# The last two value products of an attention block, issued behind the next block's first scores

## The chip, the cores and the metric

One Trainium2 chip, all 8 cores. Each core computes one of the 8 sequences of the batch, with the same weights and no exchange between cores. The metric is the device time in microseconds of the slowest core.

## The reference

A pre-norm transformer layer on x of 8 x 2048 x 1024: attention with 16 heads of 64, then a feed-forward part with ternary weights and hidden width 4096.

```python
x = x + attn(layernorm(x))     # softmax(q k^T / 8) v, then @ wo.T + bo
h = silu(ln @ w1.T * s1) * (ln @ w2.T * s2)        # ln = layernorm(x)
h = gelu(h @ h1.T * sh1)
h = gelu(h @ h2.T * sh2)
x = x + (h @ w3.T * s3)
```

## The kernel before

One core holds its sequence of 2048 tokens. The stages follow one another: layernorm, attention, output projection, second layernorm, feed-forward part. TensorE, ScalarE (ACT), VectorE (DVE) and the two DMA queues each run their own list of instructions, written out by hand and tied by counting semaphores. Each engine takes its list strictly in order.

**The attention stage** is a list of 32 blocks `I`, `ILIST` (L335): 8 head pairs `j` times 4 quarters `qq` of the 2048 queries (512 each). A block goes through its keys in 16 chunks `c` of 128 keys. For one chunk of one block:

- `emit_scores(t, I, c)` (L423): two matmuls (one for each head of the pair) into `ps_sc`, which has two halves that alternate by `c % 2`. Before them TensorE waits until the exponential two chunks earlier has read its half (L427 to L429). The chunks are counted on through the blocks, so chunk 0 waits for chunk 14 of the block before, and chunk 1 for its chunk 15.
- ACT takes one exponential over 128 x 1024 (L724) from `ps_sc` into one of four slots of `pbuf`.
- `emit_att(t, I, c)` (L441): two matmuls that multiply these probabilities with the values and accumulate, over the 16 chunks, into `ps_aE` and `ps_aO`. It waits for the exponential of its chunk (L443). There is one `ps_aE` and one `ps_aO` for all blocks, so chunk 0 of a block also waits (L445) until DVE has copied the sums of the block before out of them.

I call these the score, the exponential and the value product of a chunk.

When the 16th value product of a block is done, DVE copies the result out: two copies of one row (the softmax denominators, L701 to L703), then two copies of 64 rows into `q_sb` (L704 to L710). The last one raises `s_dcp`, for which value product 0 of the next block waits.

Between the chunks TensorE also works for the next head pair (the table `side`, L616 to L633). These side items all use one PSUM tile, `ps_x`, and wait until DVE has read its previous content (`pe_use_slot`). They are issued ahead of the score of their chunk:

- `qq` 0: four projections (`emit_proj`, 16 matmuls each) at chunks 0, 4, 8, 12, each followed by a DVE instruction (L471) that empties `ps_x`. For the first head pair there are also 16 chunks of values, and the projections sit at 2, 6, 10, 14.
- `qq` 1 and 2: two small norm products (`emit_norm`, 2 matmuls) at chunks 1 and 3. Behind each of them DVE does a maximum over 1024 values (L507), and the product at chunk 3 waits for the first of these.
- `qq` 3: one small broadcast (`emit_crep_T`) at chunk 1.
- The last head pair has no side items.

On DVE the side work of a block stands ahead of the result copies of that block, and the copies stand ahead of the side work of the next block. ACT loads a table at its first instruction of each head pair.

Of the kernel before, what the change touches and what calls it, by code (L numbers as in the profile page):

```python
# [16 lines left out]
TC = S // 128  # L17
# [40 lines left out]
def build_nc():  # L58
# [95 lines left out]
    with es:  # L154
# [34 lines left out]
        def vop(v, meth, *a, **kw):  # L189
            v.wait_ge(s_v, n["v"])  # L190
            getattr(v, meth)(*a, **kw).then_inc(s_v, 1)
            n["v"] += 1
            return n["v"]
# [142 lines left out]
        NI = len(ILIST)  # L336
# [31 lines left out]
        with (  # L368
# [54 lines left out]
            def emit_scores(t, I, c):  # L423
                j, qq = ILIST[I]
                if c == 0:
                    t.wait_ge(s_qk, j + 1)
                wv_ = exp0 + I * TC + c - 1  # L427
                if wv_ > 0:
                    t.wait_ge(s_exp, wv_)  # L429
                bufo = (c % 2) * 1024  # L430
                ins = None
                for hh in range(2):
                    p0 = hh * 64
                    ins = t.matmul(  # L434
                        ps_sc[:, bufo + hh * TQ: bufo + (hh + 1) * TQ],
                        k_sb[p0:p0 + 64, j * S + c * 128: j * S + (c + 1) * 128],
                        q_sb[p0:p0 + 64, j * S + qq * TQ: j * S + (qq + 1) * TQ],
                        start=True, stop=True)
                ins.then_inc(s_scx, 1)
# [25 lines left out]
            with nc.Block() as blk:  # L465
# [134 lines left out]
                for j in range(NPAIR):  # L600
# [10 lines left out]
                    for qq in range(4):  # L611
                        I = I0 + qq

                        @blk.tensor
                        def _(t, j=j, qq=qq, I=I, jn=jn, have_next=have_next):
                            side = {}  # L616
                            if qq == 0 and have_next:
                                ppos = (2, 6, 10, 14) if j == 0 else (0, 4, 8, 12)
                                for gi, (w, hh) in enumerate(
                                        (("q", 0), ("q", 1), ("k", 0), ("k", 1))):  # L620
                                    side.setdefault(ppos[gi], []).append(
                                        ("proj", jn, w, hh))
                                if j == 0:
                                    for c in range(TC):
                                        side.setdefault(c, []).insert(0, ("v", c))
                            elif qq == 1 and have_next:
                                side[1] = [("qn", jn, 0)]
                                side[3] = [("qn", jn, 1)]
                            elif qq == 2 and have_next:
                                side[1] = [("kn", jn, 0)]  # L630
                                side[3] = [("kn", jn, 1)]
                            elif qq == 3 and have_next:
                                side[1] = [("cr", jn)]  # L633
                            for c in range(TC):
                                for item in side.get(c, ()):
                                    kind = item[0]
                                    if kind == "v":
                                        emit_vchunk(t, item[1])
                                    elif kind == "proj":
                                        emit_proj(t, item[1], item[2], item[3])  # L640
                                    elif kind == "qn":
                                        qn_pe[(item[1], item[2])] = emit_norm(
                                            t, item[1], item[2], s2q_val[item[1]])
                                    elif kind == "kn":
                                        kn_pe[(item[1], item[2])] = emit_norm(
                                            t, item[1], item[2], s2k_val[item[1]])
                                        if item[2] == 1:
                                            pe_knrm[item[1]] = n["pe"]
                                    else:
                                        emit_crep_T(t, item[1])  # L650
                                emit_scores(t, I, c)
                                if c >= 2:
                                    emit_att(t, I, c - 2)
                            emit_att(t, I, TC - 2)
                            emit_att(t, I, TC - 1)

                        @blk.vector
                        def _(v, j=j, qq=qq, I=I, jn=jn, have_next=have_next):
                            if qq == 0:
                                if j == 0:  # L660
                                    ppos = {2: ("q", 0), 6: ("q", 1),
                                            10: ("k", 0), 14: ("k", 1)}
                                    for c in range(TC):
                                        v.wait_ge(s_pe, vch_pe[c])
                                        v.wait_ge(s_v, n["v"])
                                        v.tensor_add(  # L666
                                            vt3[:, c * 16:(c + 1) * 16, 0:64],
                                            ps_x[:].rearrange("p (h e) -> p h e", e=64),
                                            bvrep_sb.rearrange("p (h e) -> p h e", e=64)
                                        ).then_inc(s_xe, 1)  # L670
                                        xu["xe"] += 1
                                        v.wait_ge(s_xe, xu["xe"])
                                        if c >= 1:
                                            v.wait_ge(s_vt, c)
                                        v.wait_ge(s_v, n["v"])
                                        v.tensor_copy(
                                            fence_vt,
                                            vt_sb[0:1, c * 16 * 65: c * 16 * 65 + 1]
                                        ).then_inc(s_vt, 1)
                                        if c in ppos:  # L680
                                            w, hh = ppos[c]
                                            emit_evac_one(v, jn, w, hh)
                                elif have_next:
                                    for w, hh in (("q", 0), ("q", 1),
                                                  ("k", 0), ("k", 1)):
                                        emit_evac_one(v, jn, w, hh)
                                if have_next:
                                    emit_qk_tail(v, jn)
                            elif qq == 1 and have_next:
                                c_qn_V(v, jn)  # L690
                            elif qq == 2 and have_next:
                                c_kn_V(v, jn)
                            elif qq == 3 and have_next:
                                emit_cneg_V(v, jn)
                            jj, qqq = ILIST[I]
                            v.wait_ge(s_att, att0 + (I + 1) * TC)
                            for kk, ps_a in ((2 * I, ps_aE), (2 * I + 1, ps_aO)):
                                if kk >= 2:
                                    v.wait_ge(sdd[kk % 2], 16 * (kk // 2))
                                dtmp_vals[kk] = vop(  # L700
                                    v, "tensor_copy",  # L701
                                    dtmp[64:65, (kk % 2) * 1024:(kk % 2) * 1024 + TQ],
                                    ps_a[64:65, :])  # L703
                            vop(v, "tensor_copy",  # L704
                                q_sb[0:64, jj * S + qqq * TQ: jj * S + (qqq + 1) * TQ],
                                ps_aE[0:64, :])
                            v.wait_ge(s_v, n["v"])
                            v.tensor_copy(  # L708
                                q_sb[64:128, jj * S + qqq * TQ: jj * S + (qqq + 1) * TQ],
                                ps_aO[0:64, :]).then_inc(s_dcp, 1)  # L710
                            n["dcp"] += 1
# [450 lines left out]
```

## Time and profile before

| | us |
|---|---|
| median of 2 runs | 3873.7 (3871.3 to 3876.1) |
| the profiled execution | 3873.9 |
| span of its slowest core (core 7) | 3872.4 |
| spans of the 8 cores | 3859.9 to 3872.4 |
| TensorE busy in it | 3384.3 |
| ACT busy | 805.4 |
| DVE busy | 479.1 |

All rows below are of core 7, in microseconds from the start of its span. The attention stage runs from about 227 to 1050 us, and the feed-forward part takes most of the rest. PE is TensorE's matmuls, PEld its weight loads.

### The profile page before, as it was taken

What the parts mean: (1) busy time and instruction counts of PE and PEld (TensorE: products, weight loads), DVE (VectorE), ACT (ScalarE), POOL (GpSimd) and SP (SyncE); (2) the same over time, 40 slices, a digit from 0 to 9 for tenths busy, and PEclk for the clock granted to TensorE, in tenths of its full rate; (3) what the DMA queues carried; (4) which work ended last, traced back from release to release, by engine and by line L of the source; (5) the groups of instructions that cost most, each with busy time, mean ns of one, the idle gap of its engine ahead of it and who ended that gap; (6) DMA issues with size and microseconds to landing.
All of it is one profiled execution on the core that took longest, in us unless ns stands there. A gap on an engine that the chain in (4) does not pass through costs nothing.

```text
span 3872.4 us, 35633 instructions; the slowest of 8 cores (3859.9 to 3872.4 us)
## 1 busy us (share of the span) xinstructions
PE 3384.3 (87%) x14708; PEld 1384.1 (36%) x14708; DVE 479.1 (12%) x453; ACT 805.4 (21%) x741; POOL 151.3 (4%) x290
## 2 busy tenths in 40 slices
PE   2378888888696588899999999998889999999999
PEld 0122222222131233344444444443334444444444
DVE  0522222222222303100000000000210000000000
ACT  1015777777601120000000000002000000000000
POOL 0000000000000011000000000001100000000000
PEclk9599899999868799999999999999999999999999
DMA  6000000001013244444444444454444444444445
GB/s 153 0 1 1 1 1 1 1 1 23 1 61 118 33 63 63 71 77 77 77 77 75 77 76 77 98 128 60 63 75 77 77 77 77 73 77 76 77 73 143
DMA packets 49614, 237.47 MB, mean 61 GB/s; under 512 B 7777, under 2 KB 7842, under 8 KB 28338
## 3 DMA queue, kind: packets, MB, share of 16 engines
q0 software_dynamic: 40176, 193.04, 29.8%
q1 hardware_dynamic: 9282, 42.15, 3.1%
q8 instruction: 122, 2.00, 0.2%
q14 instruction: 34, 0.28, 0.0%
HBM read 411.19 MB, written 16.78 MB: 111 GB/s over the span
## 4 chain that ended last, share of the span: by engine, by line
PE 59%; DMA 5%; issue 1%; ACT 1%; DVE 0%; POOLq 0%; ACTq 0%; DVEq 0%
PE ps_f L1018 59%; DMA wb<-w 5%; ACT hbufA L1038 1%; DMA wb<-h 0%; DVE hbufB L1054 0%; DVE ostg L1065 0%; ACT hbufB L1038 0%; POOLq L988 0%; ACTq L1034 0%; DVEq L1052 0%; DVEq L1051 0%; DVEq L1064 0%; DVEq L1062 0%
## 5 line engine op out<-in xcount | busy, mean ns | idle before, releaser
L1018 PE MATMUL ps_f<-hbufB,wb 128*128 128x512 bf16 x5120 | 1109.7, 380 | 16.3 <-DMA wb<-h 13.4
L1018 PE MATMUL ps_f<-hbufA,wb 128*128 128x512 bf16 x4096 | 884.4, 379 | 2.9 <-ACT hbufA L1038 2.9
L1018 PEld LDWEIGHTS ps_f<-hbufB,wb 128*128 128x128 bf16 x5120 | 501.6, 98 | 624.4 <-issue 23.5
L724 ACT ACTIVATE pbuf<-ps_sc,cneg 128x1024 bf16<-128x1024 f32 x512 | 531.0, 1130 | 237.9 <-PE ps_sc L434 237.5
L1018 PEld LDWEIGHTS ps_f<-hbufA,wb 128*128 128x128 bf16 x4096 | 400.6, 98 | 486.7 <-issue 3.9
L1018 PE MATMUL ps_f<-act_bf,wb 128*128 128x512 bf16 x2048 | 456.5, 380 | 129.2 <-DMA wb<-w 61.8
L1018 PEld LDWEIGHTS ps_f<-act_bf,wb 128*128 128x128 bf16 x2048 | 194.5, 98 | 392.3 <-issue 175.2
L1065 DVE SCALAR_TENSOR_TENSOR ostg<-ps_f,s_sb,x2rb 128x1024 f32<-128x1024 f32 x16 | 20.5, 1284 | 1993.0 <-PE ps_f L1018 1993.0
L454 PE MATMUL ps_aE<-pbuf,vt_sb 128*65 128x512 bf16 x512 | 218.7, 427 | 47.7 <-DVE q_sb L708 32.2
L434 PE MATMUL ps_sc<-q_sb,k_sb 64*128 64x512 bf16 x1024 | 211.5, 408 | 48.8 <-ACT pbuf L724 34.8
L1038 ACT ACTIVATE hbufB<-ps_f,sh_sb 128x1024 bf16<-128x1024 f32 x64 | 71.4, 1116 | 815.9 <-PE ps_f L1018 815.9
L1038 ACT ACTIVATE hbufA<-ps_f,sh_sb 128x1024 bf16<-128x1024 f32 x64 | 71.4, 1116 | 784.7 <-PE ps_f L1018 784.7
L454 PE MATMUL ps_aO<-pbuf,vt_sb 128*65 128x512 bf16 x512 | 208.6, 407 | 0.0
L434 PEld LDWEIGHTS ps_sc<-q_sb,k_sb 64*128 64x128 bf16 x1024 | 57.4, 94 | 284.6 <-issue 284.4
L1054 DVE SCALAR_TENSOR_TENSOR hbufB<-ps_f,s_sb,hbufA 128x1024 bf16<-128x1024 f32 x64 | 82.2, 1284 | 466.5 <-PE ps_f L1018 466.5
L989 POOL DMA_DIRECT2D wb<-h x128 | 67.6, 528 | 1684.0 <-PE ps_f L1018 1652.0
L454 PEld LDWEIGHTS ps_aE<-pbuf,vt_sb 128*65 128x65 bf16 x512 | 56.7, 111 | 191.1 <-issue 191.0
L1038 ACT ACTIVATE hbufA<-ps_f,s_sb 128x1024 bf16<-128x1024 f32 x64 | 71.4, 1116 | 193.0 <-PE ps_f L1018 193.0
L1038 ACT ACT_TABLE_LOAD x4 | 5.1, 1283 | 497.9 <-PE ps_f L1018 497.9
L989 POOL DMA_DIRECT2D wb<-w x142 | 74.9, 528 | 811.2 <-PE ps_f L1018 811.2
L229 PE MATMUL ps_sxa<-xbuf,onescol_sb 128*1 128x512 f32 x64 | 30.8, 626 | 71.8 <-PEq L296 71.8
L398 PE MATMUL ps_x<-act_bf,wqld 128*128 128x512 bf16 x256 | 66.2, 418 | 6.6 <-DVE vt_sb L666 3.1
(93 smaller groups left out, 992.9 us busy)
## 6 DMA issues: line engine op xcount, KB each, us to landing
wb<-h POOLq DMA_DIRECT2D x128, 1024.0 KB, 8.5
wb<-w POOLq DMA_DIRECT2D x128, 256.0 KB, 4.0
wb<-w POOLq DMA_DIRECT2D x16, 1024.0 KB, 9.2
xrb<-xst SPq DMA_DIRECT2D x8, 1024.0 KB, 5.9
x2hbm<-x2buf SPq DMA_DIRECT2D x8, 1024.0 KB, 16.3
x2rb<-x2hbm SPq DMA_DIRECT2D x16, 512.0 KB, 9.6
out_fm<-ostg SPq DMA_DIRECT2D x16, 512.0 KB, 8.8
wqld<-wq POOLq DMA_DIRECT2D x1, 2048.0 KB, 13.8
```

The lines of the kernel that those rows point to most:

```text
L229: t.matmul(ps_sx[:, nn * 512:(nn + 1) * 512], onescol_sb, src[:, k * S + nn * 512: k * S + (nn + 1) * 512], start=(k == 0), stop=(k == KD ...
L398: ins = t.matmul(ps_x[:, nn * 512:(nn + 1) * 512], wsb[:, j * 1024 + k * 128: j * 1024 + (k + 1) * 128], act_bf[:, k * S + hh * 1024 + nn ...
L434: ins = t.matmul(ps_sc[:, bufo + hh * TQ: bufo + (hh + 1) * TQ], k_sb[p0:p0 + 64, j * S + c * 128: j * S + (c + 1) * 128], q_sb[p0:p0 + 64 ...
L454: ins = t.matmul(ps_a[:, :], vt_sb[:, vslot: vslot + 65], pbuf[:, sb + hh * TQ: sb + (hh + 1) * TQ], start=(c == 0), stop=(c == TC - 1))
L724: sc.activation(pbuf[:, (c % 4) * 1024:(c % 4) * 1024 + 1024], ps_sc[:, (c % 2) * 1024:(c % 2) * 1024 + 1024], AF.Exp, bias=cneg[:, j:j + ...
L989: g.dma_start(wb[i % 2][:, 0: kc * 128], src[m]).then_inc(swl[i % 2], 16)
L1018: ins = t.matmul(ps_f[:, (i % 2) * 1024 + nn * 512:(i % 2) * 1024 + (nn + 1) * 512], wb[i % 2][:, k * 128:(k + 1) * 128], rhs[:, k * rstri ...
L1038: sc.activation(dst[:, m * THALF:(m + 1) * THALF], ps_f[:, (i % 2) * 1024:(i % 2) * 1024 + 1024], func, scale=ssb[:, m:m + 1]).then_inc(s_ ...
L1054: v.scalar_tensor_tensor(hbufB[:, m * THALF:(m + 1) * THALF], ps_f[:, (i % 2) * 1024:(i % 2) * 1024 + 1024], s2_sb[:, m:m + 1], hbufA[:, m ...
L1065: v.scalar_tensor_tensor(ostg[:, (nst % 2) * 1024:(nst % 2) * 1024 + 1024], ps_f[:, (i % 2) * 1024:(i % 2) * 1024 + 1024], s3_sb[:, m:m + ...
```

## The change

Only the order of TensorE's own list changes. Before, a block's value products 14 and 15 were issued at its end, ahead of the next block's first score. Now they are issued in the next block: value product 14 behind that block's score 0, value product 15 behind its score 1. Side items of chunks 0 and 1 therefore now stand ahead of them. The last block still issues its own at its end. No instruction is added or removed, and every wait stays as it was.

```diff
                                 emit_scores(t, I, c)
+                                if c <= 1 and I >= 1:
+                                    emit_att(t, I - 1, TC - 2 + c)
                                 if c >= 2:
                                     emit_att(t, I, c - 2)
-                            emit_att(t, I, TC - 2)
-                            emit_att(t, I, TC - 1)
+                            if I == NI - 1:
+                                emit_att(t, I, TC - 2)
+                                emit_att(t, I, TC - 1)
```

## Rows read from the trace of the kernel before

**Rows 1.** Busy time by stretch, blocks 1 to 31: us, then each engine, clock, DMA.

```profile
333.00:1050.00 717.00, 605.14 (x2446) 172.96 (x2444) 180.46 (x246) 523.29 (x504) 0.53 (x1) 0.92 0.02 4
```

**Rows 2.** Page, costliest groups, value products: busy, mean ns | idle before, releasers.

```profile
L454 PE MATMUL ps_aE<-pbuf,vt_sb 128*65 128x512 bf16 x512 | 218.7, 427 | 47.7 <-DVE q_sb L708 32.2
```

**Rows 3.** Timeline (start, us, engine, line, instruction), entry of block 25, with norm products.

```profile
904.47 1.12 ACT L724 ACTIVATE pbuf<-ps_sc,cneg 128x1024 bf16<-128x1024 f32 x1
...
905.74 0.38 PE L454 MATMUL ps_aE<-pbuf,vt_sb 128*65 128x512 bf16 x1 [0.41 <-ACT pbuf L724]
...
906.26 0.39 PE L434 MATMUL ps_sc<-q_sb,k_sb 64*128 64x512 bf16 x2
...
906.58 0.59 PE L494 MATMUL ps_x<-q2buf,onescol_bf 128*1 128x512 bf16 x2
906.81 3.13 ACT L724 ACTIVATE pbuf<-ps_sc,cneg 128x1024 bf16<-128x1024 f32 x3 [1.22 <-PE ps_sc L434]
907.11 0.39 PE L434 MATMUL ps_sc<-q_sb,k_sb 64*128 64x512 bf16 x2
...
908.07 0.39 PE L434 MATMUL ps_sc<-q_sb,k_sb 64*128 64x512 bf16 x2 [0.57 <-ACT pbuf L724]
...
909.66 1.21 DVE L507 TENSOR_REDUCE crow<-ps_x 1x1 f32<-1x1024 f32 x1
909.77 0.38 PE L454 MATMUL ps_aE<-pbuf,vt_sb 128*65 128x512 bf16 x1 [1.31 <-DVE q_sb L708]
...
911.02 0.59 PE L494 MATMUL ps_x<-q2buf,onescol_bf 128*1 128x512 bf16 x2 [0.65 <-DVE crow L507]
...
912.09 1.12 ACT L724 ACTIVATE pbuf<-ps_sc,cneg 128x1024 bf16<-128x1024 f32 x1 [2.15 <-PE ps_sc L434]
```

**Rows 4.** Timeline, entry of block 19, with the broadcast.

```profile
753.56 3.13 ACT L724 ACTIVATE pbuf<-ps_sc,cneg 128x1024 bf16<-128x1024 f32 x3
...
755.82 0.38 PE L454 MATMUL ps_aE<-pbuf,vt_sb 128*65 128x512 bf16 x1
...
757.67 0.38 PE L514 MATMUL ps_x<-crow,ones_sb 1*128 1x1 f32 x2
...
757.98 0.39 PE L434 MATMUL ps_sc<-q_sb,k_sb 64*128 64x512 bf16 x2
```

**Rows 5.** Timeline, entry of block 20, with projections at chunks 0 and 4.

```profile
774.67 0.41 PE L454 MATMUL ps_aE<-pbuf,vt_sb 128*65 128x512 bf16 x1
...
776.37 0.38 PE L454 MATMUL ps_aE<-pbuf,vt_sb 128*65 128x512 bf16 x1 [0.41 <-ACT pbuf L724]
...
776.79 3.62 PE L398 MATMUL ps_x<-act_bf,wqld 128*128 128x512 bf16 x16
...
780.34 0.61 PE L434 MATMUL ps_sc<-q_sb,k_sb 64*128 64x512 bf16 x4
780.59 1.28 DVE L471 TENSOR_SCALAR q_sb<-ps_x,bqs 128x1024 bf16<-128x1024 f32 x1 [0.34 <-PE ps_x L398]
780.87 1.28 ACT L724 ACT_TABLE_LOAD   x1 [4.65 <-PE ps_sc L434]
782.17 4.13 ACT L724 ACTIVATE pbuf<-ps_sc,cneg 128x1024 bf16<-128x1024 f32 x4
...
785.21 3.62 PE L398 MATMUL ps_x<-act_bf,wqld 128*128 128x512 bf16 x16
...
789.31 1.12 ACT L724 ACTIVATE pbuf<-ps_sc,cneg 128x1024 bf16<-128x1024 f32 x1 [3.01 <-PE ps_sc L434]
```

**Rows 6.** Timeline, entry of block 1: first norm product, value product 0.

```profile
336.30 0.59 PE L494 MATMUL ps_x<-q2buf,onescol_bf 128*1 128x512 bf16 x2 [0.69 <-DVE q2buf L191]
...
339.45 0.61 PE L454 MATMUL ps_aE<-pbuf,vt_sb 128*65 128x512 bf16 x1 [2.02 <-DVE q_sb L708]
```

**Rows 7.** Behind the entry of block 18: busy time of a stretch; ACT's timeline.

```profile
741.40:744.80 3.40, 3.40 (x10) 0.59 (x8) 1.65 (x4) 1.80 (x2) 0.00 (x0) 0.50 0.00 0
...
744.12 1.12 ACT L724 ACTIVATE pbuf<-ps_sc,cneg 128x1024 bf16<-128x1024 f32 x1 [0.42 <-PE ps_sc L434]
```

## Prediction, written before the changed kernel ran

> **What bounds the kernel now.** The diff touches only the attention stage, so I read that stretch first, by busy time. From 333 to 1050 us, blocks 1 to 31, TensorE is busy 605 and ACT 523 of 717 us [rows 1]: neither is full, so waits at some places set the pace. The page's group of value products names one: TensorE sat idle 47.7 us ahead of them, 32.2 of it released by DVE's last result copy, L708 [rows 2]. The third view, the timeline at the entry of a block, shows where. There I write T for the end of the old block's exponential 15, and count from it.
>
> In [rows 3] T is 904.47 + 1.12 = 905.59. Value product 15 starts at T+0.15 and score 0 at T+0.67. Exponential 0 starts at T+1.22, so ACT has stood still for 1.22 us: this is the gap that the change reaches. But ACT then does only three exponentials (3.13 us, so 1.0 us apart) and stands still again, 2.15 us, until exponential 3 starts at T+6.50. The reason for this second gap is on TensorE: score 3 is queued behind value product 0, which starts only at 909.77, released by DVE's copies. From value product 15 (905.74) to value product 0 (909.77) it is 4.03 us. I call this the copy chain. Behind it come the second norm product, which waits for DVE's maximum (started 909.66), 1.25 us later, and exponential 3, another 1.07 us later.
>
> So before exponential 3 there are two paths. By ACT it could start at T+1.22+3.02, that is T+4.24. By the copy chain it starts at T+0.15+4.03+1.25+1.07 = T+6.50, and this is what the row shows. The copy chain is 2.3 us the longer one (1.0 us in an entry without norm product). What counts is therefore when value product 15 starts, not when score 0 does.
>
> **The change, part by part.** Nothing is added or removed, so every cost is one of place. I rebuild each kind of entry with the steps of the rows.
>
> *Score 0 moves ahead.* It waits only for exponential 14. In [rows 4] T is 753.56 + 3.13 = 756.69, and value product 14, which waits for the same exponential, starts at 755.82, T-0.87. Score 0 now starts there. Exponential 0 follows 15 at once: 1.22 us less of standing still. This is worth nothing by itself, because exponentials 0 to 2 then end at about T+3.1 and exponential 3 still waits for the copy chain.
>
> *Value product 15 moves back, and with it the chain.* On TensorE the steps are 0.32 us from a score to what follows it, 0.52 us from a value product to what follows it, and 0.53 us for a norm product [rows 3]. With norm products (blocks of `qq` 1 and 2): score 0 at T-0.87, value product 14 at T-0.55, norm product at T-0.03, score 1 at T+0.50, value product 15 at T+0.82. It was T+0.15: 0.67 us later. Queued behind it on TensorE are score 2, value product 0 and then everything of the block, and on DVE the four copies and the maximum behind them. Exponential 3 comes at T+0.82+4.03+1.25+1.07 = T+7.17 instead of T+6.50. There are 14 such entries. In 13 it is 13 x 0.67 = 8.7 us. The 14th, block 1, has its first norm product waiting for DVE until 336.30 [rows 6]. Value product 15 then comes at 336.30+0.53+0.32 = 337.15, value product 0 at 341.18 instead of 339.45: 1.7 us.
>
> With the broadcast (`qq` 3, 7 entries): it takes 0.31 us [rows 4], so score 1 starts at T-0.03+0.31 = T+0.28, value product 15 at T+0.60, 0.45 us later. 7 x 0.45 = 3.2 us. Without side items (the last head pair, 3 entries): score 1 waits for exponential 15, T+0.15, and value product 15 follows at T+0.47, 0.32 us later. 3 x 0.32 = 1.0 us.
>
> *Entries with projections* (`qq` 0, 6 entries), [rows 5], T = 776.22. Before, projection 0 ran from 776.79 and hid all four copies. Exponential 0 came at 782.17 behind a table load, projection 4 at 785.21, exponential 4 at 789.31. Now projection 0 can start 0.42 us behind value product 13 (774.67), at 775.09. Score 0 follows 3.55 us later at 778.64, the table load 0.53 and exponential 0 another 1.30 us later, at 780.47, 1.7 us earlier. But value products 14 and 15 now stand behind the projection. Product 15 starts at 778.64+0.32+0.52+0.32 = 779.80, product 0 at 783.83. Score 3, value product 1 and the end of it let TensorE reach projection 4 at 783.83+0.52+0.32+0.42 = 785.09. It also needs `ps_x` emptied: DVE does that behind the copies, from about 783.7 for 1.28 us, and with 0.15 us of release this is 785.13. So projection 4 gains 0.1 us of the 1.7, and with it all that follows. 6 x -0.1 = -0.6 us. The seventh entry of this kind, block 28, has the table load without a projection. The load of 1.3 us lengthens ACT's path before to T+1.22+1.30+3.02 = T+5.54. The copy chain now gives T+0.47+4.03+1.07 = T+5.57. I take nothing.
>
> *The copies themselves* keep their work. They are bounded by what [rows 3] show. A gain could come only if they ran faster, for which there is no reason in the change.
>
> Sum of the places: 8.7 + 1.7 + 3.2 + 1.0 - 0.6 = **+14 us**.
>
> *The clock.* The mean granted clock over the stretch is 0.92 [rows 1]. As the clock has the two levels 1.0 and 0.5 (2.4 and 1.2 GHz), about 2 x 0.08 x 717 = 115 us are at the lower one. One such stretch, 741.4 to 744.8, lies just behind an entry's waits [rows 7]. In it ACT stands still 0.42 us before an exponential of 1.12, so a chunk takes 1.54 us instead of 1.0: 3.4 us hold 2.2 chunks and lose 1.2 us. There are thus about 34 such stretches (115 / 3.4) for 31 entries. The change moves TensorE's work at an entry forward. In the norm kind only score 2 (T+1.14) lies between T+1.3 and T+4.85, where before, the longest wait was 1.31 us [rows 3]. Between no further stretch and one more at each entry (31 x 1.2 = 37 us) I take four more, **+5 us**, near the lower end, because most entries have theirs already and TensorE's total idle time per block grows little.
>
> The Trainium skill, "TensorE: Matmul & The Clock Gate", section "Why this matters for your kernels", warns that long idle gaps between bursts of matmuls bring back the half clock. The trace agrees that stretches at 0.50 lie behind the entries' waits. By this rule alone each entry would be hit again, which is the second rival below.
>
> **Forecast: 3873.9 + 14 + 5 = 3893 us** (the profiled execution's own time, 0.2 above the median of the runs), 0.5% more. Chance 0.74. This case's own range is 3879 to 3910.
>
> **Rivals.**
>
> *The removed gap reaches the end* (the other side: faster). If value product 0 did not hold score 3, each of the 24 entries without projection would give 1.22 us and each of the six with it 1.7 us: 29 + 10 = 39 us, 3835 us. For it speaks that ACT does stand still 1.22 us at each entry. Against it, the copy chain of 4.03 us. In the entry without side items, before is the later of T+4.24 and T+0.15+chain+1.07, and after is T+0.47+chain+1.07. They are equal at a chain of 2.7 us, and only below that is the change a gain. Chance 0.07.
>
> *Clock falls at every entry.* One more stretch at half clock in each: 3873.9 + 14 + 37 = 3925 us. For it speaks the emptier time between T+1.3 and T+4.85, against it that the entries have about one each already. Chance 0.08.
>
> *No net change.* The later value product 15 is made good because less falls at the lower clock, or because TensorE's waits take it up: 3869 to 3879 us. Against it: behind exponential 3 ACT runs its chunks back to back, so there is no slack in a block in which 0.67 us could be lost. Chance 0.11.
>
> **How the numbers follow.** The measurement can tell about 2% from no change, that is 77 us (below 3796 or above 3951). None of the four cases gets there: the dearest is 3925, the cheapest 3835. I leave 0.01 for faster and 0.01 for slower, for an effect that I don't see, and 0.98 for within 2%. The range of 8 in 10 goes from 3876, within the case of no net change, to 3914, between the forecast's own upper end and the rival of the clock.
>
> **What would show it.** In the changed kernel's timeline at an entry of the kind of [rows 3], exponential 0 follows 15 with no gap, value product 15 starts at T+0.8, the distance to value product 0 is again 4.0 us, and ACT stands still once, about 4.0 us, before exponential 3 at T+7.2 at full clock. In the page, the idle time ahead of value products released by L708 grows: score 2 now starts at T+1.15 instead of T+2.48, so with norm products the wait behind it is 3.3 instead of 1.3 us, without them 3.0, and 1.7 where a projection stands ahead. That makes 32.2 + 14 x 2.0 + 10 x 1.7 + 6 x 1.7 = 87 us. At the entries with projections, exponential 0 comes 1.7 us earlier against T and projection 4 at T+8.9, as before. The mean clock of the stretch falls by about 0.01. The forecast is wrong if the copies start before value product 15 is due, if the chain is shorter than 2.7 us, or if the mean clock moves by more than 0.02.

## The result, and the profile after

The changed kernel is slower: the ratio of its time to the time before is **1.0068, with a 95% interval of 1.0056 to 1.0080**, which on 3875 us is **26 us**. Its profiled execution took 3899.95 us, against 3873.93 before. The forecast was 3893 us in a range of 3876 to 3914, so the direction and the range hold, and the size was too small by about 7 us.

The page of the changed kernel, value products (busy, mean ns | idle before, releasers).

```profile
L454 PE MATMUL ps_aE<-pbuf,vt_sb 128*65 128x512 bf16 x512 | 222.7, 435 | 87.6 <-DVE q_sb L711 85.6
```

The idle time of TensorE that DVE's last result copy ends (L711 here, L708 before) has gone from 32.2 us [rows 2] to 85.6 us. The busy time by stretch, with the granted clock third from the end:

```profile
333.00:1050.00 717.00, 596.91 (x2386) 170.23 (x2384) 174.49 (x240) 509.04 (x491) 0.54 (x1) 0.90 0.02 4
```

Against [rows 1], ACT gets 509 instead of 523 us of work done in the same 717 us, and the clock is 0.90 instead of 0.92. At the entry of a block with norm products the timeline (start, us, engine, instruction) now reads:

```profile
649.70 4.39 ACT L727 ACTIVATE pbuf<-ps_sc,cneg 128x1024 bf16<-128x1024 f32 x4
650.02 0.39 PE L434 MATMUL ps_sc<-q_sb,k_sb 64*128 64x512 bf16 x2
650.34 0.41 PE L454 MATMUL ps_aE<-pbuf,vt_sb 128*65 128x512 bf16 x1
...
650.89 0.59 PE L494 MATMUL ps_x<-q2buf,onescol_bf 128*1 128x512 bf16 x2
651.42 0.39 PE L434 MATMUL ps_sc<-q_sb,k_sb 64*128 64x512 bf16 x2
651.74 0.41 PE L454 MATMUL ps_aE<-pbuf,vt_sb 128*65 128x512 bf16 x1
...
655.80 0.56 PE L454 MATMUL ps_aE<-pbuf,vt_sb 128*65 128x512 bf16 x1 [3.12 <-DVE q_sb L711]
...
657.05 1.01 PE L494 MATMUL ps_x<-q2buf,onescol_bf 128*1 128x512 bf16 x2 [0.26 <-DVE crow L507]
657.99 0.60 PE L434 MATMUL ps_sc<-q_sb,k_sb 64*128 64x512 bf16 x2
...
658.76 9.37 ACT L727 ACTIVATE pbuf<-ps_sc,cneg 128x1024 bf16<-128x1024 f32 x9 [4.67 <-PE ps_sc L434]
```

The first row is exponentials 15, 0, 1 and 2 in one piece: ACT's gap of 1.22 us of [rows 3] is gone. (T is again the end of the old block's exponential 15, and times are counted from it.) The first of them ends at T = 650.8. Score 0, value product 14, the norm product and score 1 follow in the order of the forecast, and value product 15 starts at 651.74, T+0.9. From it to value product 0 (655.80) it is 4.06 us, as before the change (4.03). ACT then stands still once, for 4.67 us, and exponential 3 starts at T+7.9. The forecast had T+7.2 for full clock, and here the clock is not full: the second norm product takes 1.01 us instead of the 0.59 of [rows 3], and score 3 0.60 instead of 0.39. The half clock begins ahead of exponential 3, within the chain that holds it. That is not new in kind. Over the eight cores and the 13 entries of this kind (block 1 apart), 98 of 104 had some half clock ahead of exponential 3 in the kernel before and all 104 in the changed one. But it takes 2.2 us of each on average instead of 1.4.

For the comparison of all kernels I took the starts of the 512 exponentials and the clock record from each trace. The tables have means over the eight cores, in us. "Stage" runs from the end of block 0's exponential 15 to the end of the last one. "At half clock" is the part of it in which the granted clock was 0.5. "Entries" is the sum over the 31 entries of the time from T to exponential 3, and "behind" is the rest. (In the traced execution of the changed order with its side items moved, further down, and in one of the others behind its ratio, the cores of one die took 0.4 to 0.6% longer, so its row has the four cores of the other die.)

| kernel | stage | at half clock | entries | behind |
|---|---|---|---|---|
| before | 705.3 | 106 | 214.7 | 490.6 |
| changed | 732.1 | 142 | 234.4 | 497.7 |

The whole difference of 26.8 us is in this stage: 19.7 us ahead of exponential 3, and 7.1 us behind it.

### The profile page after: what moved, and what is told of

Read it like the earlier page. It is cut to its first block, busy times and chain, and to the rows that moved or that the text cites. A ratio compares the mean times of both kernels' runs of the same rounds, so it can differ in the third digit from the quotient of the medians.

```text
span 3898.4 us, 35633 instructions; the slowest of 8 cores (3886.1 to 3898.4 us)
## 1 busy us (share of the span) xinstructions
PE 3395.7 (87%) x14708; PEld 1386.0 (36%) x14708; DVE 479.2 (12%) x453; ACT 804.2 (21%) x741; POOL 152.0 (4%) x290
## 4 chain that ended last, share of the span: by engine, by line
PE 59%; DMA 5%; issue 1%; ACT 0%; DVE 0%; POOLq 0%; DVEq 0%; ACTq 0%
PE ps_f L1021 59%; DMA wb<-w 5%; DMA wb<-h 1%; ACT hbufA L1041 0%; DVE hbufB L1057 0%; DVE ostg L1068 0%; ACT hbufB L1041 0%; POOLq L991 0%; ACTq L1037 0%; DVEq L1055 0%; DVEq L1054 0%; DVEq L1067 0%; DVEq L1065 0%
## 5 line engine op out<-in xcount | busy, mean ns | idle before, releaser
L454 PE MATMUL ps_aE<-pbuf,vt_sb 128*65 128x512 bf16 x512 | 222.7, 435 | 87.6 <-DVE q_sb L711 85.6
L191 DVE COPY dtmp<-ps_aE 1x512 f32<-1x512 f32 x32 | 22.0, 689 | 417.7 <-PE ps_aO L454 417.7
```

The costliest lines, as they stand in the source:

```text
L454: ins = t.matmul(ps_a[:, :], vt_sb[:, vslot: vslot + 65], pbuf[:, sb + hh * TQ: sb + (hh + 1) * TQ], start=(c == 0), stop=(c == TC - 1))
```

## The experiments

Times of several executions are given as ratios to the kernel before, measured on the same chip.

**Take ACT's gap away and leave value product 15 in its place.**

```diff
                                 emit_scores(t, I, c)
+                                if c == 0 and I >= 1:
+                                    emit_att(t, I - 1, TC - 2)
+                                    emit_att(t, I - 1, TC - 1)
```

(shown against the kernel before; as in the change, the two products are left out at the end of every block but the last)

> Score 0 of a block is issued ahead of the old block's value products 14 and 15, but both products stay ahead of score 1 and its side items. ACT's gap of 1.22 us at the entry goes away, and value product 15 still starts at T+0.15 (T is the end of exponential 15). Theory of the copy chain: exponential 3 stays at T+6.5 with norm products and at T+5.25 without; only the six entries with projections gain 0.4 us each, so about 3871 us, and ACT's removed gap shows up again ahead of exponential 3 (3.4 us instead of 2.2 us). Theory that ACT's gap at the entry is what costs: 24 x 1.22 + 6 x 1.7 = 39 us less, 3835 us. Theory that the emptier wait brings more time at half clock, as in the changed kernel: 3871 plus up to 12, about 3883 us.

Measured: ratio 1.0003 (0.9990 to 1.0016), profiled execution 3872.9 us. ACT's timeline at the entry of block 9:

```profile
522.19 5.13 ACT L728 ACTIVATE pbuf<-ps_sc,cneg 128x1024 bf16<-128x1024 f32 x5 [3.01 <-PE ps_sc L434]
528.05 2.12 ACT L728 ACTIVATE pbuf<-ps_sc,cneg 128x1024 bf16<-128x1024 f32 x2 [0.73 <-PE ps_sc L434]
532.96 1.11 ACT L728 ACTIVATE pbuf<-ps_sc,cneg 128x1024 bf16<-128x1024 f32 x1 [2.79 <-PE ps_sc L434]
```

The first row is exponentials 12 to 15 and 0. Exponential 0 follows exponential 15 without a gap, and nothing is won. The time comes back as 0.73 us ahead of exponential 1 and 2.79 us ahead of exponential 3, together 3.5 us, where the kernel before stood still for 1.22 and 2.15 us. In the norm entries exponential 3 stands on average 6.96 us behind T, against 7.06 before. The gap was worth nothing. This decides between the copy chain and the first rival.

**Shorten the copy chain to two copies, in both orders.** `dtmp` has 65 rows and only its last was used. Here the whole sum goes there in one copy for each head, and the casts into `q_sb` come later. In short form:

```diff
-    dtmp[64:65, ...] <- ps_a[64:65, :]        # one for each head
-    q_sb[0:64, ...]   <- ps_aE[0:64, :]
-    q_sb[64:128, ...] <- ps_aO[0:64, :]       # raises s_dcp
+    casts(I - 1)                              # q_sb <- dtmp of the block before
+    dtmp[0:65, 0:TQ]         <- ps_aE[0:65, :]
+    dtmp[0:65, 1024:1024+TQ] <- ps_aO[0:65, :]    # raises s_dcp
```

> The order of the kernel before. Instead of four copies, two copies of 65 rows each (sums and denominator row together, into the staging buffer) free the sums; the two casts into q_sb read the staging buffer later, behind the next block's side work on DVE. The copy chain from value product 15 to value product 0 should fall by two copies, 4.03 - 2 x 0.785 = 2.46 us. Theory of the copy chain: with norm products exponential 3 comes at T+4.93 instead of T+6.50 (14 x 1.57 = 22 us), without them ACT's own path T+4.24 decides instead of T+5.25 (10 x 1.0 us): 32 us less, 3842 us, and some less time at half clock on top. Theory that the second gap is not the copies' doing (the clock or the norm products alone): no change, 3874 us.

> The same two copies in the order of the changed kernel. The chain of 2.46 us is below the 2.7 us at which the change was said to break even for an entry without side items. Theory: against the run with two copies in the old order the entries with norm products lose 0.67 us each (9 + 1 us), those with the broadcast or none gain 0.1 to 0.2 us (1.5 us), and those with projections gain 1.65 us each (10 us), since projection 4 no longer waits for late copies: about 1 us less than that run, 3841 us, so the change's loss of 26 us is gone. Theory that the new order costs by itself, whatever the copies take (its clock or its order): again about 26 us above that run, 3868 us.

Measured: 0.9844 (0.9824 to 0.9863) in the old order, 0.9841 (0.9822 to 0.9860) in the changed order. The page of the first and of the second, value products:

```profile
L454 PE MATMUL ps_aE<-pbuf,vt_sb 128*65 128x512 bf16 x512 | 208.3, 407 | 15.8 <-ACT pbuf L732 12.8
```

```profile
L454 PE MATMUL ps_aE<-pbuf,vt_sb 128*65 128x512 bf16 x512 | 210.3, 411 | 39.1 <-DVE dtmp L716 38.0
```

In the old order the wait for DVE has left the row. In the timeline of that kernel, the entry of a block with the broadcast:

```profile
546.61 0.69 DVE L191 COPY dtmp<-ps_aE 65x512 f32<-65x512 f32 x1 [11.31 <-PE ps_aO L454]
...
546.85 10.16 ACT L732 ACTIVATE pbuf<-ps_sc,cneg 128x1024 bf16<-128x1024 f32 x10 [1.22 <-PE ps_sc L434]
...
547.40 0.69 DVE L713 COPY dtmp<-ps_aO 65x512 f32<-65x512 f32 x1
...
548.43 0.41 PE L454 MATMUL ps_aE<-pbuf,vt_sb 128*65 128x512 bf16 x1
```

ACT keeps its gap of 1.22 us and then runs on through ten exponentials: value product 0 (548.43) is ready when it is wanted. Both kernels took the same time, so the loss of the change is gone with a chain of 2.5 us, as the break-even of 2.7 us said. It is gone in the way that was expected, too. The norm entries lose still (from T to exponential 3: 4.89 us in the old order, 5.87 in the changed), those with the broadcast are even (4.34 and 4.30), and the blocks with projections gain (32.9 and 30.2 us for a block). What was not expected is the size: 60 us less instead of 32. The table of the stage has the reason in its second column.

| kernel | stage | at half clock | entries | behind |
|---|---|---|---|---|
| two copies, old order | 644.8 | 27 | 173.5 | 471.2 |
| two copies, changed order | 646.0 | 32 | 173.6 | 472.4 |

The entries gave 41 us, and 19 us came from behind exponential 3, where TensorE and ACT have the same instructions in the same order as before and only the two casts on DVE are new: there were 27 us at half clock instead of 106.

**Make the chain longer, without any other order.** One of the four copies is done twice.

```diff
-                            vop(v, "tensor_copy",
-                                q_sb[0:64, ...], ps_aE[0:64, :])
+                            for _r in range(2):
+                                vop(v, "tensor_copy",
+                                    q_sb[0:64, ...], ps_aE[0:64, :])
```

> The kernel before with one of the four result copies done twice, so that the copy chain is 0.785 us longer and no order changes. Theory of the copy chain: exponential 3 is 0.785 us later in each of the 24 entries without projections, 19 us, and nothing changes where a projection hides the copies; with more time at half clock, as the changed kernel had, 5 to 12 us on top: about 3903 us. Theory that the chain is not what holds exponential 3: no change, 3875 us.

Measured: 3893.1 us in the profiled execution and 3897.8 in another, where the kernel before took 3867 to 3875 us on the same chip (too few executions for an interval). That is some 23 to 27 us more, where 28 were expected (3903 against 3875). Page, value products:

```profile
L454 PE MATMUL ps_aE<-pbuf,vt_sb 128*65 128x512 bf16 x512 | 220.8, 431 | 67.1 <-DVE q_sb L709 51.8
```

The wait for the last copy grew by 19.6 us, the sum of the entries by 21.0 us (214.7 to 235.7), the time at half clock by 19 us. This one addition of 0.785 us to the chain makes nearly the picture of the changed kernel, with no order touched: the norm entries have exponential 3 at 7.94 us here and at 7.97 in the changed kernel. One thing differs. The chain alone makes 19 us in the 24 entries, and the stage grew by 22 us (705.3 to 727.2), 0.9 us of it behind exponential 3. So 19 us more at half clock cost only about 3 us here.

**Fill TensorE's empty time.** Repeats of score 3's matmuls stand between score 2 and value product 0. They write what score 3 overwrites later, so they only keep TensorE busy.

```diff
+                                if c == 2 and qq != 0:
+                                    t.wait_ge(s_exp, exp0 + I * TC + 2)
+                                    for _r in range(6):      # 3 in the kernel before
+                                        ... the two matmuls of score 3, no increment
```

(the last line in short form)

> The changed kernel with six repeats of score 3's two matmuls between score 2 and value product 0 of every block without projections at its start. They write the half of the score tile that score 3 overwrites later and take about 1.3 us of the 2.9 to 3.3 us in which TensorE has no matmul. The copy chain is as in the changed kernel, so at full clock exponential 3 should stand at T+7.17 with norm products and T+5.7 with the broadcast. Theory that 14 us of the change's loss are the chain and the rest is time at half clock: with the clock held up in these 24 entries, 3874 + 14 less about 25 to 30 us of the half clock that the kernel before had too: about 3862 us, and a mean clock above 0.95 in the attention stage. Theory that half clock costs nothing because all that stands there waits anyway: unchanged at 3901 us, or more by the repeats.

> The kernel before with three repeats of score 3's matmuls between score 2 and value product 0 in the blocks without projections at their start (0.65 us, ending ahead of the copies' end; more don't fit between exponential 1 and the copies' end). With it the difference that the change makes is measured with the clock held up on both sides. Theory that the change's loss is 14 us of chain plus half clock: this kernel takes about 3862 us, and the changed kernel with its filler (3882 us) lies 14 us of chain, and some 6 us of slower projection blocks, above it, with time at half clock similar in both. Theory that the loss is half clock only: the two kernels with filler take the same time, 3882 us.

Measured: the changed kernel with repeats 1.0023 (1.0004 to 1.0041), against 1.0068 without them, so added work made it 17 us faster. The kernel before with repeats 0.9977 (0.9962 to 0.9992). Busy time by stretch of the first, with the clock third from the end:

```profile
333.00:1040.00 707.00, 617.40 (x2718) 187.49 (x2716) 175.57 (x241) 510.27 (x497) 0.53 (x1) 0.96 0.02 4
```

| kernel | stage | at half clock | entries | behind |
|---|---|---|---|---|
| changed, with repeats | 707.6 | 55 | 225.9 | 481.7 |
| before, with repeats | 692.2 | 57 | 220.1 | 472.1 |

With the clock mostly up, the entries of the changed kernel show the chain as it was worked out. The earliest exponential 3 in a norm entry comes at 7.25 us, with the broadcast at 5.78, without side items at 5.66. The earliest in the kernel before were 6.50, 5.25 and 5.31. That is 0.75, 0.53 and 0.35 us, for 0.67, 0.45 and 0.32 worked out. The first number of the expectation, 3862 us, was missed by 20 us. The blocks with projections, which had no repeats, took 34.2 us each, against 32.5 in the kernel before and 33.3 in the changed one, and had 5.9 us each at half clock, against 2.1 and 3.9. Block 28, also without repeats, took 21.0 us against 19.4. Against the kernel before, from which the 3862 was worked out, this makes 12 of the 20 us, and the rest is open.

The second kernel took 3861.0 us for the 3862 expected, but that is in part luck of the chip, on which the kernel before took 3867 to 3875: by its ratio it won 9 us and not 12. And it is not the clean partner that I meant it to be. In the entry of a block with the broadcast its repeats ran at half clock themselves:

```profile
749.79 1.47 PE L656 MATMUL ps_sc<-q_sb,k_sb 64*128 64x512 bf16 x6 [0.61 <-ACT pbuf L733]
...
751.18 0.64 PE L454 MATMUL ps_aE<-pbuf,vt_sb 128*65 128x512 bf16 x1
```

DVE's last copy had started at 749.66 and took 0.68 us, so value product 0 came 0.7 us later than it could have. The difference of the two kernels with repeats, 0.0046 or 18 us, therefore agrees with 14 us of chain and some for the projections (34.2 us a block against 33.1), but does not measure it.

**Move what stands ahead of value product 15.** The norm products and the broadcast go from chunks 1 and 3 to 5 and 9, in both orders, and then in the changed order with six repeats.

```diff
-                                side[1] = [("qn", jn, 0)]
-                                side[3] = [("qn", jn, 1)]
+                                side[5] = [("qn", jn, 0)]
+                                side[9] = [("qn", jn, 1)]
```

(the same for `kn`; the broadcast from 1 to 5)

> The order of the kernel before, four copies, but the norm products and the broadcast of qq 1 to 3 stand at chunks 5 and 9 (5) instead of 1 and 3 (1). Theory of the copy chain: behind value product 0 no norm product waits for DVE's maximum, so exponential 3 comes at T+0.15+4.03+1.07 = T+5.25 in these entries too, 1.25 us earlier in 14 entries (block 1 a little more): 18 to 20 us less, 3855 us. Theory that the side items stand in time that is idle anyway: no change, 3875 us.

> The same side items at chunks 5 and 9, in the changed order. Nothing stands between value product 14 and score 1 now, so value product 15 should be late by 0.32 us in all 24 entries without projections, and not by 0.67 or 0.45: 24 x 0.32 - 0.6 = 7 us above the run before this, about 3862 us, and some more for half clock. Theory that the change costs its 26 us through idle time and clock alone, wherever the side items stand: 26 us above, 3881 us.

> The changed order with the side items at chunks 5 and 9, which took 22 us more than the same kernel in the old order although exponential 3 came only 5 us later in sum, now with six repeats of score 3 in TensorE's empty time between score 2 and value product 0 (not in blocks with projections). Theory that the other 17 us were time at half clock behind the entries: they go away, and with some of the half clock of the old order too, about 3862 us. Theory that something else in the new order costs them: 3885 us as without the repeats.

Measured: 0.9968 (0.9956 to 0.9980) in the old order, 1.0042 (1.0024 to 1.0061) in the changed one, and 0.9929 (0.9910 to 0.9949) in the changed one with repeats. The last was expected at 3862 us and took 3847.6.

| kernel | stage | at half clock | entries | behind |
|---|---|---|---|---|
| side items later, old order | 694.7 | 91 | 194.3 | 500.3 |
| side items later, changed order | 717.0 | 125 | 199.0 | 518.0 |
| the same with repeats | 676.6 | 24 | 196.9 | 479.7 |

The old order gave 20 us in the entries as expected, and 10 us of it were lost behind them: 5 us in the 14 blocks whose norm products now stand there, and 4 us in the six blocks with projections, whose instructions are unchanged and which had 3.4 us each at half clock instead of 2.1. The changed order was expected 7 us above it and came out 22 us above. The entries answer for 5 of these (5.37 to 5.79 us in those without side items). The other 18 us lie behind exponential 3, where the order of the instructions is the same. The third kernel shows what they are: with the repeats the mean clock is 0.97,

```profile
333.00:1040.00 707.00, 613.76 (x2743) 189.42 (x2754) 193.54 (x247) 518.85 (x504) 0.54 (x1) 0.97 0.02 4
```

and the part behind exponential 3 falls by 38 us, the entries staying within 2. So the moving of side items confirmed the small term and, with it, that a larger share than I had given belongs to the clock.

**Build on the chain.** Score 0 ahead of value products 14 and 15, both ahead of score 1, value product 0 behind score 3, side items at 5 and 9, projection 0 at chunk 1, and first with four copies, then with two, then with each projection in two halves.

```diff
                                 emit_scores(t, I, c)
+                                if c == 0 and I >= 1:
+                                    emit_att(t, I - 1, TC - 2)
+                                    emit_att(t, I - 1, TC - 1)
+                                if c == 3:
+                                    emit_att(t, I, 0)
-                                if c >= 2:
+                                if c >= 3:
                                     emit_att(t, I, c - 2)
```

(the order of scores and value products alone, against the kernel before; the two products are left out at a block's end again)

> Order alone, with the four copies of the kernel before: score 0, then value products 14 and 15, then score 1; value product 0 behind score 3; side items at chunks 5 and 9; projection 0 at chunk 1. The chain of 4.03 us no longer holds score 3 but score 4: exponential 4 comes 0.15+4.03 to value product 0, 0.52+0.42+0.1 to score 4 and 0.55 behind it, about T+5.8, where ACT alone would be at T+4.0. Theory of the copy chain: 1.7 us of standing still remains in each of the 24 entries, less what the run with two copies has too, so about 30 us above that run (3772): 3800 us, 75 us below the kernel before. Theory that only fewer copies helped there: no better than the run with the side items moved, 3862 us.

> A kernel built on the copy chain: two copies; side items at chunks 5 and 9; score 0 ahead of value products 14 and 15, both ahead of score 1 (no gap on ACT and product 15 not late); projection 0 at chunk 1 instead of 0; value product 0 behind score 3 instead of ahead of it, so that the chain of 2.46 us holds back no score. Theory: ACT runs through the 24 entries without a gap, a block takes 16 x 1.005 = 16.1 us instead of 19.3 to 21.0, and an entry with projections is about 2.2 us shorter: about 115 us less, 3757 us. Theory that another wait takes the chain's place (the probability slots, the projection tile): 3800 us or more, with ACT idle ahead of another exponential than 3.

> The kernel before this, with each projection of the pairs 1 to 6 in two halves of 8 matmuls at two chunks (1 and 2, 4 and 6, 8 and 10, 12 and 13). TensorE's work in such a block is 16 x 0.87 + 4 x 3.55 = 28.1 us and ACT's 16.1, and the block took 33 us before because ACT runs dry in each projection and TensorE waits for it afterwards. Theory: with halves TensorE waits less, 4 us less in each of the 6 blocks, 24 us below the run before this, about 3735 us. Theory that the wait for the emptied projection tile sets the pace: no difference between the two.

| kernel | measured | stage | at half clock | entries | behind |
|---|---|---|---|---|---|
| orders, four copies | 3835.3 and 3837.4 us (before 3874 to 3877) | 667.7 | 82 | 123.1 | 544.5 |
| orders, two copies | 0.9735 (0.9718 to 0.9753) | 602.9 | 1 | 123.4 | 479.5 |
| and projections in halves | 0.9711 (0.9693 to 0.9729) | 595.0 | 3 | 119.6 | 475.4 |

With four copies exponential 3 is on time (3.26 us in the norm entries), and the wait has moved one place on, ahead of exponential 4, as ACT's timeline shows:

```profile
645.34 3.13 ACT L730 ACTIVATE pbuf<-ps_sc,cneg 128x1024 bf16<-128x1024 f32 x3 [0.21 <-PE ps_sc L434]
650.45 1.12 ACT L730 ACTIVATE pbuf<-ps_sc,cneg 128x1024 bf16<-128x1024 f32 x1 [1.99 <-PE ps_sc L434]
```

It came 35 us short of the 3800 us: the wait is up to 2.0 us, not 1.7, and the exponentials behind it are slowed at half clock, which I had not counted there and which still takes 82 us. With two copies the wait is gone as well. In the same view of that kernel, exponentials 1 to 4 of a block are one piece, and the next ones follow after 0.28 us:

```profile
435.88 4.23 ACT L738 ACTIVATE pbuf<-ps_sc,cneg 128x1024 bf16<-128x1024 f32 x4 [0.21 <-PE ps_sc L434]
...
440.39 5.32 ACT L738 ACTIVATE pbuf<-ps_sc,cneg 128x1024 bf16<-128x1024 f32 x5 [0.28 <-PE ps_sc L434]
```

A block with norm products takes 17.15 us there, 21.11 before, and 16.1 was expected. That kernel was expected at 3757 us and its profiled execution took 3775.7. The halves took 1.5 us from each of the six blocks with projections (29.8 to 28.3) instead of 4, since those blocks had already come down from 32.5 by the order alone: 28.3 is about the 28.1 us of TensorE's own work, so there was no more to win. The last kernel is the fastest of all: 3765.2 us, 2.9% below the kernel before. It was expected at 3735. The intervals of the last two ratios overlap, so that the halves help at all rests on the stage times of the two traces (602.9 and 595.0).

## Why the prediction was right or wrong

*What bounds the entry.* Right. The copy chain is 4.06 us in the changed kernel (4.03 forecast). Made longer by one copy it costs what it should (21.0 us in the entries for 19), and made shorter by two it gives the time back. The wait released by the last copy was forecast to rise from 32.2 to 87 us and reads 85.6.

*Score 0 ahead: worth nothing.* Right. The gap taken away alone gives 1.0003.

*Value product 15 later: +14 us.* Right in kind and nearly in size. At full clock the three kinds of entry lose 0.75, 0.53 and 0.35 us (0.67, 0.45 and 0.32 forecast). In the entry of block 1 value product 0 and exponential 3 both come 1.8 us later (7.94 to 9.72 for the latter), and 1.7 was forecast. With 13, 7, 3 and 1 of them this makes 16 us.

*Projection entries: -0.6 us.* Their exponential 3 stayed where it was (9.13 and 9.19 us behind T), so the gain of 1.7 us of exponential 0 was eaten as worked out. But their blocks became 0.7 us longer (32.54 to 33.26), 4 us in six, at half clock behind the entry.

*The clock: +5 us.* This is the step that was mis-sized. I had taken all time at half clock of the kernel before as stretches as long as the one in [rows 7], 3.4 us, which made about 34, and forecast four more of them, each worth 1.2 us. In fact there were 24.5 per core with a mean of 4.3 us, and the changed kernel has 28.1 with a mean of 5.1 us. So about four were added, as forecast, but all became longer, and the time at half clock rose by 36 us (106 to 142), not by 14. Of the 26.8 us of the stage, 16 are the chain, so about 11 are left for the clock, and not 5. That is 0.3 us for each us at half clock, near the price of the forecast (1.2 for 3.4). The quantity was wrong.

The price is a mean, though, of two that differ. Split at exponential 3, the changed kernel has 20 us more at half clock ahead of it and loses 3 to 4 us there beyond the chain. The kernel with the extra copy has 14 us more and loses 2, and the repeats in the changed kernel took away 39 us and brought 8. That is 0.15 to 0.25 us for each. Behind exponential 3 the changed kernel has 15 us more and loses 7. There the repeats took away 93 us at half clock and brought 38 in the kernel with its side items moved, 48 and 16 in the changed kernel, 55 and 18 in the kernel before. That is 0.3 to 0.5 for each. Ahead of exponential 3 the lower clock costs less because most of that time is the copy chain, which stays at 4.1 us in the mean of the changed kernel's norm entries, although all of them have some half clock.

The prediction also named a sign of being wrong: a mean clock that moves by more than 0.02, where 0.01 was forecast. Over the stretch of [rows 1] the view has 0.92 and 0.90. Over the stage of the table, all cores, it went from 0.925 to 0.903, just past that bound. The sign belongs to this step.

The Trainium skill, "TensorE: Matmul & The Clock Gate", section "Why this matters for your kernels", asks for no long idle gaps between bursts of matmuls. The traces agree with its direction: the idle time ahead of value product 0 went from 1.31 to 3.12 us in a norm entry, and the time at half clock with it. The rival that was built on it, one more stretch at each of the 31 entries (+37 us), went too far: 3.6 were added.

*The rivals.* That the removed gap reaches the end is refuted. That nothing changes on balance is refuted by the interval. With the chain at 2.5 us it is what happens.

What I can't settle is why the changed order with side items moved has 34 us more at half clock although its entries are only 5 us longer. That it is the clock is shown by the repeats. How the place of the idle time decides how long the lower clock lasts is not shown by any of these kernels.

## What to carry to other kernels

A gap on an engine is worth its length only if what follows is not held by something else: add up each path to the first instruction behind which the engine runs on, and here that was exponential 3 and not exponential 0. Issuing work earlier on an in-order engine pushes other work back, and if the pushed one starts a chain through another engine into a single PSUM tile, its start matters more than the gap. Shorten such a chain first (one copy of all 65 rows instead of two), and put it behind more independent work (value product 0 behind score 3). With four copies the second alone only moved the wait to exponential 4. The Trainium skill, "Perfetto Trace Analysis", section "Matmuls", advises to rotate matmul groups through PSUM banks so that the emptying of one overlaps the next. Here the two sum tiles do not rotate, and the traces agree that their emptying holds the next group: TensorE stands idle 3.12 us ahead of value product 0 in the changed kernel's row.

## What was not expected of the hardware

Time at half clock can add to a gain or a loss made elsewhere, but not in a fixed proportion: 41 us won in the entries by two copies brought 19 more behind them, and 21 us lost there by an extra copy only 0.9. Matmuls that compute nothing new made a kernel faster: 17 us in the changed kernel, and about 40 us in the one with its side items moved.

A DVE copy of 65 rows x 512 from PSUM takes 0.69 us, as long as one of a single row (0.69) or of 64 rows (0.68), so copying the denominator row by itself saves nothing. The cast from SBUF of 64 x 512 takes less: 0.42 us, or 0.94 us for two, one behind the other.
